# ScalarE's spare logarithms of a two-layer graph network, served in three groups between the last units' own logarithms and roots

## The chip, the core and the metric

The kernel runs on one core of a Trainium2 chip. The metric is the device time of one execution in microseconds (us), as the median of several executions. TensorE multiplies matrices, VectorE and ScalarE work elementwise, GpSimd issues the gathers, and SyncE issues the plain transfers. Each engine works through its own list of instructions in order and meets the others only at semaphores.

## What is computed

Two message-passing layers over 6250 nodes of 128 channels and 100000 edges, sorted by receiver, with a residual and a normalisation behind each:

```
x = layernorm(x + L0(x, edge_weight, src, dst))
x = layernorm(x + L1(x, edge_attr_3, edge_weight, src, dst))

L0: h = x @ W_lin.T
    ef = (softplus(basis(r) @ Wf1 + bf1) - log 2) @ Wf2 + bf2
    agg = segment_sum(h[src] * ef, dst)
    out = (softplus(agg @ Wm1 + bm1) - log 2) @ Wm2 + bm2
L1: w = three small matrices with silu between them, from the edge length
    messages of scalars and vectors from w, the sender's row and the direction
    out = segment_sum(messages, dst) @ W_out
```

The softplus is made of an exponential and a logarithm, and the inverse root of a normalisation of a logarithm and an exponential, all on ScalarE.

## The kernel before

**Edges.** The padded 100352 edges are cut into 196 halves of 512 (`halves`). For each half GpSimd issues four indirect gathers of 128 sender rows (L479) into one of four slots of `sent`; it may fill a slot again once the message of four halves before is made. TensorE makes the filter of the half (L833, L835), VectorE multiplies it with the gathered rows (L1226 in layer 0; L1242 to L1261 in layer 1) and builds one-hot rows of the receivers (L1187), TensorE sums the messages into a window of 128 nodes (L848), and VectorE adds that window to `sums` (L1200). In a step `h` of a layer's loop VectorE treats the message of half `h - 4` and the window of half `h - 6`. In layer 1 the filter of a pair of halves starts with a product (L904), a Silu on ScalarE (L735), a second product (L912) and a second Silu (L742).

**Nodes.** The 6250 nodes are cut into 13 units, of which the first 12 have 512 nodes and the last has 106. The first eleven (`early`) get all their edges before the end of layer 0 and are finished inside its loop. The last two (`late`, units 11 and 12; `b` and `c` in `finish0`) can only be finished once layer 0 is through. A unit's finish is: a product (L927), the capping of its values on VectorE (`cap_unit`, L1323), exponential and logarithm on ScalarE (`unit_soft_log`, L648 and L650), a maximum on VectorE (`max_unit`, L1330), a second product with the features added (L833, L835, L932), statistics (L1339, L1343), the inverse root on ScalarE (`root`, L657 and L660), normalising (L1350), a transposition (L947, L1363) and the product that gives the rows of layer 1's table (L956, L1368). SyncE stores those rows (L589). `finish0` does this for the two late units and for what remains of unit 10 (`a`). GpSimd begins layer 1's gathers when the last store has landed, and VectorE clears the second half of `sums` at the same signal (L1578).

**The spare service.** TensorE and VectorE hold a second branch for edges that aren't sorted, which isn't taken with these inputs. ScalarE has no branch: one straight list serves both. Behind the late units' logarithms and roots stand 13 logarithms for the other branch (`unit_soft_log(dense0_any, u)`), `all_roots(dense0_any)` (L666, L669) and the load of the table of Silu (L728), and only then layer 1. In the sorted branch these spare instructions work on buffers that nobody needs any more, released by increments of `dense0_any["capped"]` that VectorE gives (L1390). The buffers `unit_soft` are the same ones, two in turn, that the units themselves use. VectorE waits for `dense0_any["inverse"]`, the end of the spare service, before it enters layer 1.

Of the kernel before, what the change touches and what calls it, by code (L numbers as in the profile page):

```python
# [160 lines left out]
def fixed_unit(number, nodes):  # L161
    if number < 0 or number * UNIT_TILES * P >= nodes:
        return None
    left = nodes - number * UNIT_TILES * P
    tiles = min(UNIT_TILES, -(-left // P))
    assert tiles == 1 or left >= tiles * P
    return Unit(number, tiles, min(P, left))
# [34 lines left out]
def build(nc, x, src, dst, edge_attr, edge_weight, W_lin, Wf1, bf1, Wf2, bf2, Wm1, bm1, Wm2, bm2,  # L202
# [4 lines left out]
    halves = iterations * SLOTS  # L207
# [5 lines left out]
    units = [fixed_unit(u, nodes) for u in range(last_unit + 1)]  # L213
    complete = complete_after(edges, nodes, halves)
    early = [u for u in units if complete[u.rel] < halves]
    late = units[len(early):]
    assert len(early) >= 2 and len(late) == 2
    width = tiles * P + P
    all_windows = width // WINDOW
    assert chans == P and pairs <= P and all_windows % 2 == 0  # L220
# [94 lines left out]
    inverse = sb("inverse", [P, len(units), UNIT_TILES])  # L315
# [51 lines left out]
    dense0, dense0_any = dense_sems("den0"), dense_sems("any0")  # L367
# [18 lines left out]
    def ways_at(h):  # L386

        return h.rel - 8 if h.counter.eng is None and 8 <= h.rel < 8 + 14 else None

    def early_at(n):  # L390

        return next((u for u in early if complete[u.rel] == n), None)
# [214 lines left out]
    def _(act):  # L607
# [36 lines left out]
        def unit_soft_log(sm, u):  # L644

            wait(act, sm["capped"], u.upto())
            tile_ = unit_soft[u.slot][:, 0:u.cols]
            a.activation(tile_, tile_, ACT.Exp).then_inc(sm["soft_e"], 1)  # L648
            wait(act, sm["soft_e"], u.upto())
            a.activation(tile_, tile_, ACT.Ln, scale=0.5, bias=half_const[:, :])\  # L650
                .then_inc(sm["soft_l"], 1)
# [65 lines left out]
        act.wait_ge(s_weights, 1)  # L717
        all_halves(iterations, layer0, 4)

        for u in late:  # L720
            unit_soft_log(dense0, u)
        for u in late:
            root(dense0, u)

        for u in units:
            unit_soft_log(dense0_any, u)
        all_roots(dense0_any)
        a.preload_act_table_set("silu_and_others")  # L728
# [360 lines left out]
    def _(dve):  # L1089
# [230 lines left out]
        def cap_unit(sm, u, source):  # L1320

            wait(dve, sm["first"], u.upto())
            v.tensor_scalar(unit_soft[u.slot][:, 0:u.cols], source[:, 0:u.cols], bm1_c, EXP_CAP,  # L1323
                            ALU.add, ALU.min).then_inc(sm["capped"], 1)

        def max_unit(sm, u, source):

            wait(dve, sm["soft_l"], u.upto())
            wait(dve, sm["second"], u.upto(2))
            v.scalar_tensor_tensor(out=unit_hid[u.slot][:, 0:u.cols], in0=source[:, 0:u.cols],  # L1330
                                   scalar=bm1_s, in1=unit_soft[u.slot][:, 0:u.cols], op0=ALU.add,
                                   op1=ALU.max).then_inc(sm["hidden"], 1)

        def statistics(sm, u, source):

            rows = slice(0, u.rows)
            wait(dve, sm["second"], u.upto())
            for t in range(u.tiles):
                last = v.bn_stats(stats[rows, u.slot, t, :], source[rows, t, :])  # L1339
            last.then_inc(sm["stats"], 1)  # L1340
            wait(dve, sm["stats"], u.upto())
            for t in range(u.tiles):
                last = v.bn_aggr(mean_var[rows, u.rel, t, :], stats[rows, u.slot, t, :])  # L1343
            last.then_inc(sm["moments"], 1)
# [26 lines left out]
        def clear_sums(u):  # L1371

            end = width if u is units[-1] else u.rel * UNIT_TILES * P + u.cols
            v.memset(sums[:, 0, u.rel * UNIT_TILES * P:end], 0.0)
# [6 lines left out]
        def finish0():  # L1381

            a, b, c = early[-1], late[0], late[1]
            cap_unit(dense0, b, bank[0])
            cap_unit(dense0, c, bank[1])
            normed_unit(a, quads[3])
            max_unit(dense0, b, bank[0])
            max_unit(dense0, c, bank[1])
            for u in units:
                dve.sem_inc(dense0_any["capped"], 1)  # L1390
            copy_turned(dense0, a, bank[3])
            statistics(dense0, b, quads[6])
            statistics(dense0, c, quads[7])
            copy_rows(dense0, a, quads[3])
            normed_unit(b, quads[6])
            normed_unit(c, quads[7])
            copy_turned(dense0, b, bank[0])
            copy_turned(dense0, c, bank[1])
            copy_rows(dense0, b, quads[6])
            copy_rows(dense0, c, quads[7])  # L1400
            for u in units:
                dve.sem_inc(dense0_any["moments"], 1)
            for u in late:
                clear_sums(u)

        def units_any():

            output_weights()
            dve.wait_ge(dense0["soft_l"], len(units))
            dve.wait_ge(dense0["inverse"], len(units))  # L1410
            for u in units:
                cap_unit(dense0_any, u, bank[0])
                max_unit(dense0_any, u, bank[0])
                statistics(dense0_any, u, quads[6])
                save_unit(dense0_any, u, quads[6])
            dve.wait_ge(dense0_any["inverse"], 1)
            for u in units:
                dve.wait_ge(dense0_any["saved"], len(units))
                normalise(u, lambda t: row_tile(u, t), inverse_all, dense0_any["normed"])
                copy_turned(dense0_any, u, bank[0])  # L1420
                copy_rows(dense0_any, u, quads[6])
                clear_sums(u)
# [17 lines left out]
        def layer0(h, base):  # L1440
            if ways_at(h) is not None and 1 <= ways_at(h) < 7:
                copy_way(ways_at(h) - 1)
            if ways_at(h) == 9:
                lengths()
            if ways_at(h) == 12:
                unit_directions()
            if h.rel == 24:
                output_weights()
            b1, b2, b4, b6 = (h.before(i) for i in (1, 2, 4, 6))
            if b1.real():  # L1450
                cap0(b1)
            if b4.real():
                one_hots(b4, L0)
                msg0(b4)
            if b6.real():
                add_window(L0, b6, 1, base)
            if b2.real():
                soft0(b2)
            u = early_at(h.rel - 8)
            if u is not None:  # L1460
                cap_unit(dense0, u, bank[3])
            u = early_at(h.rel - 9)
            if u is not None:
                max_unit(dense0, u, bank[3])
                clear_sums(u)
            u = early_at(h.rel - 10)
            if u is not None:
                statistics(dense0, u, quads[3])
            u = early_at(h.rel - 11)
            if u is not None and u is not early[-1]:  # L1470
                normed_unit(u, quads[3])
            u = early_at(h.rel - 12)
            if u is not None and u is not early[-1]:
                copy_turned(dense0, u, bank[3])
            u = early_at(h.rel - 13)
            if u is not None and u is not early[-1]:
                copy_rows(dense0, u, quads[3])
# [57 lines left out]
        def layer0_any(h):  # L1535
            if ways_at(h) == 0:
                for part in range(6):
                    copy_way(part)
            if ways_at(h) == 9:
                lengths()  # L1540
            if ways_at(h) == 13:
                unit_directions()
            cap0(h)
            soft0(h)
            msg0(h)
            every_window(L0, every[0], h, 1)
# [14 lines left out]
        with dve.Else():  # L1561
            steps[0] = own_steps
            copy_turn(dstT)
            for k in range(all_windows):
                last = v.tensor_scalar(windows_iota[:, k * WINDOW:(k + 1) * WINDOW], iota[:],
                                       float(k * WINDOW), None, ALU.add)
            then(last)
            for u in units:
                dve.sem_inc(dense0["capped"], 1)
                dve.sem_inc(dense0["moments"], 1)  # L1570
            for q in range(2):
                dve.sem_inc(every[0]["window"][q], 1)
                dve.sem_inc(every[0]["added"][q], 1)
            for_halves(dve, iterations, layer0_any, 0, range(2, 6))
            units_any()
# [47 lines left out]
```

## Time and profile before

| | |
|---|---|
| median of 3 runs | 2057.03 us (2056.96 to 2058.91) |
| profiled execution | 2045.77 us, span 2044.0 us |
| TensorE busy | 1784.7 us (87%) |
| GpSimd busy | 1496.7 us (73%) |
| VectorE busy | 1409.2 us (69%) |
| ScalarE busy | 635.8 us (31%) |
| mean granted TensorE clock | 0.872 |

The busy shares are means over the whole span: layer 0 takes its first half and layer 1 its second, and the change lies in the 30 us between them. The granted clock is a share of full speed: 1.00 is 2.4 GHz and 0.50 is 1.2 GHz. The profiled execution is 11.3 us shorter than the median of the timed ones.

### The profile page before, as it was taken

The page shows a single profiled execution, that of the slowest core. Times are in us where ns is not written, and L with a number is a line of the kernel's source. Part 1 is how long each engine was busy: PE and PEld are TensorE (multiplying, and loading weights), DVE is VectorE, ACT ScalarE, POOL GpSimd, SP SyncE. Part 2 cuts the span into 40 slices and gives each one's busy share as a digit, 9 for nine tenths or more (in the row PEclk, how much of TensorE's full clock was granted, in tenths as well). Part 3 has the DMA queues.
Part 4 walks back from the last instruction along what each step waited for, and adds up shares of the span by engine and source line. Part 5 has one row for each costly group of instructions (what it writes and reads, how often), then busy time and mean ns, then how long its engine had stood idle before and what let it go on. Part 6 is the DMA issues. An engine that isn't in the chain of part 4 may idle for free.

```text
span 2044.0 us, 30183 instructions
## 1 busy us (share of the span) xinstructions
PE 1784.7 (87%) x10130; PEld 1340.0 (66%) x10130; DVE 1409.2 (69%) x3184; ACT 635.8 (31%) x951; POOL 1496.7 (73%) x1610
## 2 busy tenths in 40 slices
PE   4877777877888778787869999999999999999997
PEld 4655665655666556565637777777766777777776
DVE  4785555656566666666647687687777777777876
ACT  4554443444444444444241111121121111112211
POOL 5777777777777777777647777777777777777774
PEclk8878778888788898889869898899899899889989
DMA  7322222222222232222311222222222222222232
GB/s 207 100 81 80 83 77 83 81 79 80 80 80 80 80 84 80 81 79 81 108 46 53 56 58 57 57 57 57 57 58 57 57 57 57 57 57 57 57 102 53
DMA packets 99487, 150.69 MB, mean 74 GB/s; under 512 B 33916, under 2 KB 59174, under 8 KB 99230
## 3 DMA queue, kind: packets, MB, share of 16 engines
q0 software_dynamic: 50656, 103.11, 18.7%
q1 hardware_dynamic: 48336, 43.56, 7.0%
q10 hardware_dynamic: 336, 2.01, 0.3%
q8 instruction: 87, 1.43, 0.3%
q14 instruction: 72, 0.59, 0.1%
HBM read 135.33 MB, written 13.21 MB: 73 GB/s over the span
## 4 chain that ended last, share of the span: by engine, by line
POOL 44%; PE 33%; issue 15%; DVE 2%; DMA 2%; ACT 1%; SPq 1%; DVEq 0%; POOLq 0%; ACTq 0%
POOL sent L479 44%; PE bank L848 15%; PE bank L833 7%; PE bank L912 3%; PE bank L904 3%; PE bank L835 2%; PE bank L1018 1%; PE bank L932 1%; DMA sent<-up_table,senders 1%; DMA radial_embedding<-basis 0%; ACT unit_in L650 0%; DMA x_sb<-in_x 0%; ACT unit_in L648 0%; DMA basis<-near_lengths 0%; PE bank L795 0%
## 5 line engine op out<-in xcount | busy, mean ns | idle before, releaser
L479 POOL DMA_INDIRECT sent<-up_table,senders x784 | 739.8, 944 | 267.7 <-issue 234.4
L479 POOL DMA_INDIRECT sent<-h_table,senders x784 | 739.9, 944 | 258.7 <-issue 237.8
L848 PE MATMUL bank<-onehot,msg 128*128 128x128 f32 x4704 | 732.7, 314 | 4.2 <-DVE msg L1261 3.2
L848 PEld LDWEIGHTS bank<-onehot,msg 128*128 128x128 f32 x4704 | 651.1, 219 | 116.2 <-issue 104.0
L833 PE MATMUL bank<-Wf_sb,hid 128*128 128x128 f32 x1568 | 258.6, 316 | 179.7 <-DVE msg L1226 178.0
L833 PEld LDWEIGHTS bank<-Wf_sb,hid 128*128 128x128 f32 x1568 | 227.1, 223 | 205.2 <-DVE msg L1226 201.8
L1226 DVE TENSOR_TENSOR msg<-bank,sent 128x512 f32<-128x512 f32 x196 | 135.4, 691 | 310.7 <-issue 251.2
L833 PEld LDWEIGHTS bank<-w_sb,h 64*128 64x128 f32 x1568 | 191.4, 189 | 170.6 <-issue 127.3
L1187 DVE TENSOR_TENSOR onehot<-relT,bank 128x512 f32<-128x512 f32 x392 | 265.9, 678 | 8.8 <-PE bank L848 6.2
L689 ACT ACTIVATE soft<-soft 128x512 f32<-128x512 f32 x196 | 122.9, 627 | 444.5 <-DVE soft L1207 444.4
L1200 DVE TENSOR_TENSOR sums<-sums,bank 128x128 f32 (+1 forms) x392 | 136.6, 348 | 165.7 <-PE bank L848 161.4
L833 PE MATMUL bank<-w_sb,h 64*128 64x128 f32 x1568 | 229.2, 287 | 11.0 <-DVE msg L1261 10.8
L742 ACT ACTIVATE h<-bank,cols 128x512 f32<-128x512 f32 x98 | 67.3, 687 | 426.2 <-PE bank L912 426.2
L735 ACT ACTIVATE h<-bank,cols 128x512 f32<-128x512 f32 x98 | 67.3, 687 | 370.3 <-PE bank L904 370.3
L835 PE MATMUL bank<-bias,ones_bf 3*128 3x512 bf16 x405 | 166.3, 411 | 0.0
L1242 DVE TENSOR_TENSOR dots<-sent,bank 128x384 f32<-128x384 f32 x196 | 108.5, 554 | 76.7 <-DMA sent<-up_table,senders 71.8
L885 PE MATMUL bank<-basis,Wf_sb 50*128 50x256 f32 x784 | 146.9, 507 | 13.9 <-ACT basis L682 13.9
L1207 DVE TENSOR_SCALAR soft<-bank,cols 128x512 f32<-128x512 f32 x196 | 145.0, 740 | 13.7 <-PE bank L885 8.6
L1216 DVE SCALAR_TENSOR_TENSOR hid<-bank,cols,soft 128x512 f32<-128x512 f32 x196 | 145.8, 744 | 9.8 <-ACT soft L691 9.8
L691 ACT ACTIVATE soft<-soft,half_const 128x512 f32<-128x512 f32 x196 | 141.4, 721 | 6.4
L885 PEld LDWEIGHTS bank<-basis,Wf_sb 50*128 50x128 f32 x784 | 86.0, 236 | 63.3 <-issue 39.1
L912 PE MATMUL bank<-h,w_sb 128*128 128x512 f32 x196 | 117.6, 685 | 9.4 <-ACT h L735 9.4
(140 smaller groups left out, 1399.9 us busy)
## 6 DMA issues: line engine op xcount, KB each, us to landing
basis<-in_edge_weight SPq DMA_DIRECT2D x196, 100.0 KB
sent<-h_table,senders POOLq DMA_INDIRECT x784
sent<-up_table,senders POOLq DMA_INDIRECT x784
basis<-near_lengths SPq DMA_DIRECT2D x196, 16.0 KB
radial_embedding<-basis SPq DMA_DIRECT2D x196, 16.0 KB
emb_in<-radial_embedding SPq DMA_DIRECT2D x98, 32.0 KB
x_sb<-in_x SPq DMA_DIRECT2D x12, 256.0 KB, 7.2
h_table<-h SPq DMA_DIRECT2D x12, 256.0 KB, 4.2
```

The source lines that it names most:

```text
L479: pool.indirect_dma_start(sent[:, n % SLOTS, j, :], None, table, bass.IndirectOffsetOnAxis(pick, 0))\
L691: a.activation(tile_, tile_, ACT.Ln, scale=0.5, bias=half_const[:, :])\
L833: t_.matmul(out_bank[0:rows, j, :], lhs(j), weight, start=(j == 0), stop=False, skip_group_check=True)
L835: return t_.matmul(out_bank[0:rows, 0:n_tiles, :], ones_bf[:, 0:rows], bias3[:, which:which + 1, :].broadcast_to([3, n_tiles, P]), start=F ...
L848: last = t_.matmul(ps[:, k, :], msg[:, p, j, k * P:(k + 1) * P], onehot[:, p, j, :], start=(j == 0), stop=(j == HALF_CHUNKS - 1))
L885: last = t_.matmul(filtA[q.slot][:, cs], Wf1_sb[rows, :], basis[rows, q.pair_slot, cs], start=True, stop=True, skip_group_check=True)
L912: t_.matmul(bank[1][:, :], w1_sb[:], h1[:, g, :], start=True, stop=True)\
L1187: v.tensor_tensor(onehot[:, p], by_chunk(relT, h).rearrange("p (j a) -> p j a", a=1) .broadcast_to([P, HALF_CHUNKS, WINDOW]), numbers[p].r ...
L1200: v.tensor_tensor(here, here, ps[:, 0:outputs, :], ALU.add).then_inc(sm["added"], 1)
L1207: v.tensor_scalar(soft[:, p, :], filtA[h.slot][:, :], bf1_c, EXP_CAP, ALU.add, ALU.min)\
L1216: v.scalar_tensor_tensor(out=hid[:, p, :], in0=filtA[h.slot][:, :], scalar=bf1_s, in1=soft[:, p, :], op0=ALU.add, op1=ALU.max)\
L1226: v.tensor_tensor(msg[:, p, :, 0:P], filtB[0], sent[:, h.slot], ALU.mult)\
```

## The change

ScalarE's 13 spare logarithms are no longer one block behind the late units' roots. `served` cuts the units into 4, 3 and 6. The first four spare logarithms stand ahead of the late units' own logarithms, the next three between these and the late units' roots, and the last six behind the roots, where `all_roots` and the table load still follow. The sum of the work is the same.

As the spare logarithms overwrite the buffers of the units, VectorE orders them with new increments and waits. In step 199 of layer 0 it releases the first four; `finish0` begins with a wait until these four are done; behind the late units' maxima it waits for its own maxima and then gives nine increments where there were thirteen. The other branch gets increments and waits to match, and its `lengths()` comes two steps earlier; none of that runs with sorted edges.

```
+    served = units[:4], units[4:7], units[7:]
...
         all_halves(iterations, layer0, 4)
 
+        for u in served[0]:
+            unit_soft_log(dense0_any, u)
         for u in late:
             unit_soft_log(dense0, u)
+        for u in served[1]:
+            unit_soft_log(dense0_any, u)
         for u in late:
             root(dense0, u)
-
-        for u in units:
+        for u in served[2]:
             unit_soft_log(dense0_any, u)
         all_roots(dense0_any)
...
         def finish0():
 
             a, b, c = early[-1], late[0], late[1]
+            dve.wait_ge(dense0_any["soft_l"], len(served[0]))
             cap_unit(dense0, b, bank[0])
             cap_unit(dense0, c, bank[1])
             normed_unit(a, quads[3])
             max_unit(dense0, b, bank[0])
             max_unit(dense0, c, bank[1])
-            for u in units:
+            dve.wait_ge(dense0["hidden"], len(units))
+            for u in served[1] + served[2]:
                 dve.sem_inc(dense0_any["capped"], 1)
             copy_turned(dense0, a, bank[3])
...
+            if h.rel == halves + 3:
+                for u in served[0]:
+                    dve.sem_inc(dense0_any["capped"], 1)
             u = early_at(h.rel - 10)
```

## Rows read from the trace of the kernel before

**Rows 1.** The waits of GpSimd over the whole span: total us, times, longest.
```profile
POOL sent L479 <- DVE msg L1261: 9.4, 14, 4.5
```

**Rows 2.** Timeline of GpSimd in layer 1: start, us, instruction, [idle before <-releaser].
```profile
1041.12 0.94 POOL L479 DMA_INDIRECT sent<-up_table,senders  x1 [23.89 <-DMA up_table<-sums]
...
1062.04 0.94 POOL L479 DMA_INDIRECT sent<-up_table,senders  x1 [1.23 <-DVE msg L1261]
...
1076.24 0.94 POOL L479 DMA_INDIRECT sent<-up_table,senders  x1 [4.52 <-DVE msg L1261]
...
2023.75 0.94 POOL L479 DMA_INDIRECT sent<-up_table,senders  x1 [0.30 <-issue]
```

**Rows 3.** Chain of work that ended last, between the layers: start, us, what.
```profile
1047.92 0.25 ACT inverse_all L669
...
1048.18 1.28 ACT L728
...
1049.48 0.69 ACT h L735
...
1050.22 2.07 PE bank L912 x2
```

**Rows 4.** Timeline of VectorE from step 199 into layer 1.
```profile
1020.11 0.69 DVE L1226 TENSOR_TENSOR msg<-bank,sent 128x512 f32<-128x512 f32 x1 [1.93 <-PE bank L848]
...
1023.92 0.99 DVE L1323 TENSOR_SCALAR unit_in<-bank,cols 128x512 f32<-128x512 f32 x2 [1.22 <-PE bank L927]
...
1031.18 0.69 DVE L1368 TENSOR_SCALAR sums<-bank 128x512 f32<-128x512 f32 x1
1031.79 1.68 DVE L1350 TENSOR_SCALAR x_sb<-bank,mean_var,inverse 128x128 f32<-128x128 f32 x5
...
1042.33 5.39 DVE L1578 MEMSET sums<- 128x6400 f32 x1 [3.36 <-issue]
1049.53 0.69 DVE L1187 TENSOR_TENSOR onehot<-relT,bank 128x512 f32<-128x512 f32 x1 [1.81 <-issue]
```

**Rows 5.** Timeline of ScalarE: the last root, the spare service's first and eighth instruction.
```profile
1031.58 0.20 ACT L660 ACTIVATE inverse<-inverse 106x1 f32<-106x1 f32 x1
1031.69 0.61 ACT L648 ACTIVATE unit_in<-unit_in 128x512 f32<-128x512 f32 x1
...
1036.15 0.72 ACT L650 ACTIVATE unit_in<-unit_in,half_const 128x512 f32<-128x512 f32 x1
```

**Rows 6.** The 13 increments of L1390: duration min/median/max, first and last start.
```profile
L1390 DVEq EVENT_SEMAPHORE  x13: 21/21/21, 1026.7 to 1027.8; - x13
```

**Rows 7.** Timeline of TensorE: a unit's second product in layer 0, then `finish0`.
```profile
1009.63 1.16 PE L833 MATMUL bank<-Wf_sb,hid 128*128 128x128 f32 x8 [2.44 <-DVE msg L1226]
...
1011.14 2.07 PE L833 MATMUL bank<-Wm_sb,unit_in 128*128 128x128 f32 x8
...
1015.55 1.92 PE L848 MATMUL bank<-onehot,msg 128*128 128x128 f32 x8
...
1022.75 1.33 PE L927 MATMUL bank<-sums,Wm_sb 128*128 128x512 f32 x4 [0.48 <-DVE sums L1200]
1026.23 0.66 PE L947 MATMUL bank<-ident,x_sb 128*128 128x128 f32 x4 [2.15 <-DVE x_sb L1350]
1026.92 1.16 PE L833 MATMUL bank<-Wm_sb,unit_in 128*128 128x128 f32 x8
...
1029.29 0.38 PE L833 MATMUL bank<-Wm_sb,unit_in 128*106 128x128 f32 x2
...
1030.09 1.06 PE L956 MATMUL bank<-W_up_sb,unit_T 128*128 128x128 f32 x8
...
1039.55 2.06 PE L904 MATMUL bank<-emb_in,w_sb 16*128 16x512 f32 x2 [2.76 <-issue]
```

**Rows 8.** Windows: stretch, us, busy of PE, PEld, DVE, ACT, POOL, granted clock, DMA.
```profile
1011.00:1018.00 7.00, 6.96 (x24) 5.17 (x24) 3.77 (x14) 0.51 (x2) 4.72 (x5) 0.51 0.23 47
1018.00:1035.00 17.00, 10.52 (x63) 7.47 (x63) 10.30 (x32) 5.93 (x14) 0.00 (x0) 1.00 0.10 20
```

More of the change, by code:

```diff
@@ L217, in build @@
     assert len(early) >= 2 and len(late) == 2
+    served = units[:4], units[4:7], units[7:]
+    assert 7 < len(early)
     width = tiles * P + P
@@ L718, in _ @@
         all_halves(iterations, layer0, 4)
+        for u in served[0]:
+            unit_soft_log(dense0_any, u)
         for u in late:
             unit_soft_log(dense0, u)
+        for u in served[1]:
+            unit_soft_log(dense0_any, u)
         for u in late:
             root(dense0, u)
-        for u in units:
+        for u in served[2]:
             unit_soft_log(dense0_any, u)
@@ L1383, in finish0 @@
             a, b, c = early[-1], late[0], late[1]
+            dve.wait_ge(dense0_any["soft_l"], len(served[0]))
             cap_unit(dense0, b, bank[0])
@@ L1388, in finish0 @@
             max_unit(dense0, c, bank[1])
-            for u in units:
+            dve.wait_ge(dense0["hidden"], len(units))
+            for u in served[1] + served[2]:
                 dve.sem_inc(dense0_any["capped"], 1)
@@ L1408, in units_any @@
             output_weights()
-            dve.wait_ge(dense0["soft_l"], len(units))
-            dve.wait_ge(dense0["inverse"], len(units))
+            dve.wait_ge(dense0["soft_l"], len(early))
+            dve.wait_ge(dense0["inverse"], len(early))
             for u in units:
@@ L1413, in units_any @@
                 max_unit(dense0_any, u, bank[0])
+                if u is served[0][-1]:
+                    for _ in late:
+                        dve.sem_inc(dense0["capped"], 1)
+                    dve.wait_ge(dense0["soft_l"], len(units))
+                if u is served[1][-1]:
+                    for _ in late:
+                        dve.sem_inc(dense0["moments"], 1)
+                    dve.wait_ge(dense0["inverse"], len(units))
                 statistics(dense0_any, u, quads[6])
@@ L1463, in layer0 @@
             if u is not None:
+                assert h.rel < halves + 3
                 max_unit(dense0, u, bank[3])
                 clear_sums(u)
+            if h.rel == halves + 3:
+                for u in served[0]:
+                    dve.sem_inc(dense0_any["capped"], 1)
             u = early_at(h.rel - 10)
@@ L1538, in layer0_any @@
                     copy_way(part)
-            if ways_at(h) == 9:
+            if ways_at(h) == 7:
                 lengths()
@@ L1567, in _ @@
             then(last)
-            for u in units:
+            for u in early:
                 dve.sem_inc(dense0["capped"], 1)
```

## Prediction

> **What bounds the kernel now.** I read the shares of the page first. No engine is full, TensorE comes nearest, and the chain of work that ended last changes between GpSimd and TensorE, so the shares don't say which of them sets the end. The waits of GpSimd do [rows 1]. In the whole of layer 1 it waits for a message 14 times and 9.4 us in sum, and the timeline shows the two waits that count, of 1.23 and 4.52 us, at the 17th and the 25th gather [rows 2]. The other twelve hold 9.4 - 1.23 - 4.52 = 3.7 us, 0.3 each, which is the pause that GpSimd makes between any two gathers (0.30 in the last row of the group). So it works without a break from 1076 us to its last gather at 2023.75. From the first gather to the last are 982.6 us; 783 steps of 1.249 us make 977.7, and the rest is what those two waits add to the usual pause: 0.93 + 4.22 = 5.15 us. Layer 1 therefore ends when GpSimd ends. Its end moves with two things: when its first gather starts, and how much of these 5.15 us stays.
>
> The first gather, at 1041.12, waits for the stores of the table, the last thing that `finish0` leads to [rows 2]. The two waits come from the other side. The chain of waits between the layers runs over ScalarE [rows 3]: the spare service ends at 1048.17, the table of Silu is loaded by 1049.47, the first Silu starts at 1049.48, and TensorE's second product at 1050.22. The first messages come late by this, and GpSimd, which by then has filled all four slots, stands.
>
> **The change, part by part.** Nothing is added on ScalarE; 13 spare logarithms stand in other places. Seven of them leave the stretch between the late roots and layer 1. A full pair of exponential and logarithm takes 1.27 us in a row: the spare service's first instruction starts at 1031.69 and its eighth, the fourth logarithm, at 1036.15 and lasts 0.72, so four pairs take 5.2 us from start to end.
>
> *The first four.* VectorE releases them in step 199, behind the window of half 193. Its increments don't wait for the arithmetic ahead of them: the 13 increments of L1390 start at 1026.7, before the maxima ahead of them end, and go 0.09 us apart [rows 6]. In step 199 VectorE was held by the message of half 195 until 1020.11 [rows 4], so I put the first increment at 1020.4. Four pairs then end at 1020.4 + 5.2 = 1025.6. `finish0` begins with the wait for them, where it capped unit 11 at 1023.92 before [rows 4]: 1.7 us later. If the increments came as early as the message, it would be 1.4; if they came only behind the window's addition, at 1021.0, it would be 2.3. Behind the waiting cap stand, on VectorE, unit 10's normalising, both maxima and everything up to the table's rows, and TensorE and SyncE wait for these. So the whole of `finish0`, the stores, GpSimd's first gather and the clearing of `sums` move by this. Before step 199 nothing moves; the 0.37 us of the four increments lies in VectorE's waits for TensorE.
>
> *The three in the middle.* They start once the maxima are done and take 3.9 us. The late roots wait for TensorE's second product and the statistics anyway. Unit 11's normalising started at 1031.79, behind the copy of unit 10's rows at 1031.18 [rows 4], which waits for TensorE and moves with the rest. I cost the three at nothing; without that cover they would put 0.2 us on it. The wait for the maxima ahead of nine increments in place of thirteen gives about as much as it takes, and the copy behind it has room: nothing.
>
> *TensorE's clock.* Between the first products of the late units and unit 10's transposition TensorE is idle for 2.15 us at full clock [rows 7]. The wait makes that 1.7 us longer, 3.9 us. The stretch before shows what may follow: after 2.44 us of idleness ahead of 1009.63 the granted clock was 0.51 from 1011 to 1018, and a group of eight products took 2.07 us instead of 1.16 [rows 7, 8]. The stretch of `finish0` had 1.00 [rows 8]. If the clock falls behind the longer pause, the second products of the late units and unit 10's last product lie in it. Unit 10's second product with its features took 1015.55 - 1011.14 = 4.4 us at half clock, and unit 11's 1029.29 - 1026.92 = 2.4 at full: 2.0 us more. The rest up to unit 10's last product, 1.9 us at full clock, would become some 3.4: 1.5 us more. All of this is on the path to the table. The price is so between 0 and 3.5; I take 2.7, as the clock may come back before the last of these products. The Trainium skill, "TensorE: Matmul & The Clock Gate", section "What's actually happening", says that throttled is the default, that activity releases it, and that the gate's phase doesn't start with the kernel. By that the fall is likely, and its moment may differ from run to run; the rows here show falls behind such pauses, and no run yet shows this pause.
>
> *GpSimd's early waits.* With 1.7 + 2.7 = 4.4 us on `finish0`, TensorE's first product of layer 1 goes from 1039.55 to 1043.95 and ends at 1046.0 [rows 7]. ScalarE's last root ended at 1031.78 [rows 5], and from there to the end of the table load at 1049.47 [rows 3] went 17.7 us; with seven pairs of 1.27 less they are 8.8. The root ends 4.4 us later, at 1036.2, and ScalarE is ready at 1045.0. So the first Silu starts when the product is there, at 1046.1, and no longer when ScalarE is free: 3.4 us earlier than 1049.48. The gathers start 4.4 us later. Against the gathers the messages gain 7.8 us, and 4.22 are enough to make the longer wait vanish; 3.6 us are left over. VectorE must be ready for the first message too. Its clearing of `sums` goes to 1046.7 and lasts 5.39 [rows 4], so its one-hot rows start between 1052.1 and 1053.9 (the 1.81 us of idleness behind the clearing gone or still there). Before, GpSimd had its first message 12.6 us behind the first Silu (1062.04 and 1049.48), by TensorE's products; now that is at 1046.1 + 12.6 = 1058.7, and VectorE keeps at least 4.8 us from its first one-hot rows to there, where it had 12.5. I take that as enough, as its one operation shown takes 0.69 us and a message is some seven of such a size or smaller. The full 5.15 us go.
>
> **The sum.** 1.7 + 2.7 - 5.15 = -0.7 us. The end behind GpSimd's last gather stays as it is. The profiled execution goes from 2045.77 to 2045.1, and as the median is 11.3 us above it for reasons that this trace doesn't show, I carry the difference over: 2057.03 - 0.7 = 2056.3. A measurement of this kernel can tell some 0.2% from no change, 4.1 us. The change takes a visible stall away and pays it back nearly whole at the table.
>
> **Rivals.**
>
> *The clock holds.* The pause of 3.9 us falls so that the fall comes late or not at all. Then `finish0` costs 1.7 alone, and the sum is 1.7 - 5.15 = -3.4 us: 2053.6. For it speaks that the pause of 2.15 us at 1026.23 had no fall behind it; against it, that one of 2.44 had one. It would still lie within 0.2%.
>
> *The stall stays (slower).* GpSimd's wait at the 25th gather is for the third message, which needs the first window to be summed. If VectorE is the late one in its place, or TensorE takes longer over its first products at half clock, nothing comes off, and the table's delay stands alone: up to 1.7 + 3.5 = 5.2 us, 2062.2, with nothing taken off. It decides when the messages gain less than some 4 us against the gathers instead of 7.8. VectorE, which keeps 4.8 us of its 12.5, is the place; but the 3.6 us left over at the longer wait would have to be used up first. Halfway it gives some 2059.
>
> *More was lost in the timed executions.* They are 11.3 us longer than the profiled one. If part of that is more waiting of GpSimd for messages in the first halves, or if TensorE sets layer 1's pace there, what counts is that the messages come 3.4 us earlier, and 6.1 with the clock held (its product then ends at 1043.3), and every microsecond of lost wait beyond the 5.15: 2051 to 2053.6. For it: nothing else in this trace is as sensitive at the start. Against: GpSimd's pace looks the same in all parts of layer 1, and 11 us may lie in layer 0.
>
> **Chances.** Forecast 0.55; clock holds 0.17; stall stays 0.11; more was lost 0.17. The forecast and the held clock are within 0.2%, but for some of their spread; the stall that stays is over it in most of its range, the last one in about its better half. Faster 0.19, same 0.68, slower 0.13. The forecast's own range is 2054.5 to 2058. The range reaches into both outer cases: 2051.5 to 2060.5.
>
> **What the profile after should show.** Four spare pairs on ScalarE from 1020.4 (right if the first exponential starts before 1021), `finish0`'s first cap at about 1025.6, a pause of TensorE of about 3.9 us and half clock behind it (a second product of unit 11 that takes 4.4 us and not 2.4), the first gather at 1045.5 (1042.8 if the clock holds), the first Silu released by TensorE and no longer by the table load, and no wait of GpSimd over 0.3 us. The first gather much later than 1046, or a wait of several us for a message still there, would make the prediction wrong on the slow side; a first gather as early as before, on the fast side.

## The result and the profile after

The changed kernel takes 2050.14 us in the median of 6 executions (2048.73 to 2056.81), the kernel before 2057.09 (2056.05 to 2059.84, 6 executions). The ratio is 0.9968 with a 95% interval of 0.9953 to 0.9983: 0.3% faster, some 7 us, where I had forecast 0.7 us. The measured median lies 1.4 us below the range and beyond the 0.2% that I had given as the border of no change.

The profiled execution of the changed kernel says the opposite at first sight. It took 2056.81 us, 11 us more than the profiled execution of the kernel before, and of the six it is the slowest. Its waits of GpSimd, for the whole span (total us, times, longest), answer to [rows 1]:

```profile
POOL sent L481 <- DMA up_table<-sums: 26.8, 1, 26.8
...
POOL sent L481 <- DVE msg L1266: 20.7, 32, 2.4
```

There were 14 waits for messages and 9.4 us; now 32 and 20.7. The wait of 4.52 us at the start of layer 1 has gone, but not every early wait, as I had forecast: before 1200 us seven are left, 5.5 us in sum and 1.2 at most. The rest, 15.2 us, lies behind 1200 us. TensorE also holds more of the chain of work that ended last (share of the span by engine, in the page of the kernel before and in that of the changed one), though this share differs between executions of one kernel as well: 29 to 39% in three further profiles of the kernel before.

```profile
POOL 44%; PE 33%; issue 15%; DVE 2%; DMA 2%; ACT 1%; SPq 1%; DVEq 0%; POOLq 0%; ACTq 0%
...
PE 47%; POOL 35%; issue 13%; DVE 3%; DMA 2%; SPq 0%; ACT 0%; DVEq 0%; ACTq 0%
```

The passage between the layers, by the timeline of the changed kernel, answers to [rows 3, 4, 7]:

```profile
1027.39 0.98 DVE L1328 TENSOR_SCALAR unit_in<-bank,cols 128x512 f32<-128x512 f32 x2 [2.22 <-PE bank L932]
...
1029.71 0.66 PE L952 MATMUL bank<-ident,x_sb 128*128 128x128 f32 x4 [2.22 <-DVE x_sb L1355]
...
1045.61 0.94 POOL L481 DMA_INDIRECT sent<-up_table,senders  x1 [26.81 <-DMA up_table<-sums]
...
1046.44 0.69 ACT L740 ACTIVATE h<-bank,cols 128x512 f32<-128x512 f32 x1 [0.83 <-PE bank L909]
```

The first gather comes at 1045.61 (forecast 1045.5) and the first Silu at 1046.44, released by TensorE (forecast 1046.1, by TensorE). But the cap that opens `finish0` comes at 1027.39 (forecast 1025.6); it was held by TensorE's product (`PE bank L932`) and not by the four logarithms, and TensorE's pause before unit 10's transposition is 2.22 us and not 3.9. The right time of the first gather came out of two wrong steps. What was off had to be the picture of the kernel before.

### The profile page after: what moved, and what is told of

Read it like the earlier page. It is cut to its first block, busy times and chain, and to the rows that moved or that the text cites. A ratio compares the mean times of both kernels' runs of the same rounds, so it can differ in the third digit from the quotient of the medians.

```text
span 2055.0 us, 30184 instructions
## 1 busy us (share of the span) xinstructions
PE 1813.6 (88%) x10130; PEld 1359.9 (66%) x10130; DVE 1410.7 (69%) x3184; ACT 635.9 (31%) x951; POOL 1497.0 (73%) x1610
## 3 DMA queue, kind: packets, MB, share of 16 engines
q0 software_dynamic: 50656, 103.11, 18.7%
## 4 chain that ended last, share of the span: by engine, by line
PE 47%; POOL 35%; issue 13%; DVE 3%; DMA 2%; SPq 0%; ACT 0%; DVEq 0%; ACTq 0%
POOL sent L481 35%; PE bank L853 21%; PE bank L838 11%; PE bank L917 5%; PE bank L909 5%; PE bank L840 3%; PE bank L1023 1%; PE bank L937 1%; DMA sent<-up_table,senders 1%; PE bank L890 0%; DMA x_sb<-in_x 0%; DMA radial_embedding<-basis 0%; DMA basis<-near_lengths 0%; PE bank L800 0%; DVE onehot L1192 0%
## 5 line engine op out<-in xcount | busy, mean ns | idle before, releaser
L853 PE MATMUL bank<-onehot,msg 128*128 128x128 f32 x4704 | 745.6, 318 | 8.7 <-DVE msg L1266 4.7
L853 PEld LDWEIGHTS bank<-onehot,msg 128*128 128x128 f32 x4704 | 662.3, 222 | 120.1 <-issue 107.9
L1212 DVE TENSOR_SCALAR soft<-bank,cols 128x512 f32<-128x512 f32 x196 | 145.2, 741 | 16.5 <-PE bank L890 11.3
L917 PE MATMUL bank<-h,w_sb 128*128 128x512 f32 x196 | 124.4, 723 | 1.6 <-ACT h L740 1.6
```

The source lines that it names most:

```text
L853: last = t_.matmul(ps[:, k, :], msg[:, p, j, k * P:(k + 1) * P], onehot[:, p, j, :], start=(j == 0), stop=(j == HALF_CHUNKS - 1))
L917: t_.matmul(bank[1][:, :], w1_sb[:], h1[:, g, :], start=True, stop=True)\
L1212: v.tensor_scalar(soft[:, p, :], filtA[h.slot][:, :], bf1_c, EXP_CAP, ALU.add, ALU.min)\
```

## The experiments

Theory G was that of the prediction: GpSimd sets the end, so its first gather and its early waits count. Theory T was the rival: TensorE sets the pace wherever its clock is at half, so what counts is how early the first messages come. The first four kernels ran beside 35 executions of the kernel before, with a median of 2057.63 and a spread from 2049.76 to 2062.97. Each has 12 executions, and each interval reaches 3 us to either side of its ratio, so differences of 1 or 2 us between two of these kernels are not resolved by their times.

**after_again**, the changed kernel unaltered:

> The changed kernel once more, to see how far executions of it differ. Theory G (GpSimd's unbroken gathers set layer 1's end, as predicted): 3 us or less below the kernel before. Theory T (stretches at half clock make TensorE slower than the gathers, GpSimd stands again and again, so what counts is how early the first messages of layer 1 come): some 7 us below, as measured, and a profile in which GpSimd waits for messages in several stretches of layer 1, at places that differ from the first profile.

Measured: 2052.11 (12 executions, 2048.77 to 2058.88), ratio 0.9982 (0.9967 to 0.9997). The gain is there again, if smaller: 5.5 us by the medians, 3.7 by the ratio, which is not taken from the two medians alone. A sign of T is there as well: behind 1200 us its GpSimd waits 24 times and 13.7 us, most of it between 1700 and 1900 us (10.0), where the first profile has most between 1400 and 1700 (8.2). Together with the six of the result, 18 executions have a median of 2050.7. A single execution of either kernel can lie 5 us and more from its median.

**gather_late**:

```diff
         pool.wait_ge(s_table, 16 * len(units))
+        for k in range(4):
+            g.memset(windows_iota[:, k * 1024:(k + 1) * 1024], 0.0)
         gather(L1, v_dram)
```

> The changed kernel with four fills of unused space, some 4 us, on GpSimd between the table's landing and its first gather of layer 1; ScalarE and TensorE unchanged. Theory G: the end moves with the first gather, +3.5 to +4 us on the changed kernel, so about 2054. Theory T: messages start as before and have room against the gathers, so 0 to +1 us.

Measured: 2053.21 (2050.2 to 2061.86), ratio 0.9984 (0.997 to 0.9999), 1.1 us above after_again with overlapping intervals. The fills took 3.63 us and the first gather came at 1050.05. Its wait for the messages before 1200 us was one of 0.3. T's small cost fits the medians better than G's 3.5 us, but with 3 us to either side neither is ruled out. One way in which a late start of the gathers could be partly made up for is that GpSimd then waits less for messages (5.3 us from the first gather to the last beyond the 977.7, against 7.3 in after_again); two profiles don't show that it is so.

**silu_late**:

```diff
         a.preload_act_table_set("silu_and_others")
+        for k in range(6):
+            a.activation(windows_iota[:, k * 512:(k + 1) * 512], unit_hid[0][:, :], ACT.Copy)
```

> The changed kernel with six copies of 128x512, some 3.5 us, on ScalarE behind the table load and ahead of the first Silu. Theory G: the messages had 3.6 us to spare against the gathers, so 0 to +1 us. Theory T: the end moves with the first Silu, +2.5 to +3.5 us.

Measured: 2051.63 (2048.7 to 2060.84), ratio 0.9975 (0.996 to 0.999), no loss to be seen against after_again. The copies took 3.23 us and the first Silu came at 1049.93. That speaks for G's reserve and against T in its pure form. The profile is a weaker test than it was meant to be: its first gather was late too, at 1047.90, so the Silu stood 2.0 us behind it, where after_again has 0.45.

**no_spare**, which leaves out the 13 spare logarithms of the branch for unsorted edges:

```diff
-        for u in served[0]:
-            unit_soft_log(dense0_any, u)
...
-            dve.wait_ge(dense0_any["soft_l"], len(served[0]))
```

> The changed kernel without any spare logarithm (the service of the branch for unsorted edges is left out, the roots of it stay) and without the wait ahead of finish0. The table is as early as in the kernel before, and the first Silu is released by TensorE at about 1041.7. Theory G: 5 us below the kernel before, that is 2052. Theory T: the messages come some 8 us earlier than before, so 8 us or more below, 2049 or less.

Measured: 2049.35 (2046.99 to 2061.24), ratio 0.9965 (0.995 to 0.998), 2.8 us below after_again, with intervals that overlap. By the medians the changed kernel has most of what the spare logarithms could give back at all. In its profile TensorE released the first Silu, as expected, at 1043.75, and the first gather came at 1042.85; `finish0` ran at full clock there, as in the first profile of the kernel before.

So neither theory was borne out as it was written: by the medians the two delays of 3 to 4 us cost about 1 us and nothing. The open question was why the kernel before, whose profiled execution took 2045.77 us, had taken 2049.76 or more in all 41 others. The next runs were for profiles: theory E puts the difference into GpSimd's early waits, theory L into its late ones.

**before_p1, before_p2, before_p3, after_p3**, both kernels unaltered:

> The kernel before again, for its profile: its first profile (2045.77) lies below all of its 41 timed executions. Theory E (early waits): a usual execution has more than 5.15 us of GpSimd's waits between 1040 and 1200, 8 us or more, as TensorE's clock falls again during its catching up, and about as much behind 1200 as the changed kernel's two profiles (6.6 and 7.6). Theory L (late waits): early waits of some 5 us as before, and the difference to the changed kernel sits behind 1400.

> As before_p1, a further profile of the kernel before. Theory E: over 8 us of GpSimd's waits before 1200. Theory L: some 5 us there, and more than the changed kernel's 6.6 and 7.6 us behind it.

> As before_p1, a third further profile of the kernel before. Theory E: over 8 us of GpSimd's waits before 1200. Theory L: some 5 us there, and more than the changed kernel's 6.6 and 7.6 us behind it.

> A further profile of the changed kernel. Both theories: first gather at about 1046, waits of GpSimd of 2 us or less before 1200; theory L: fewer of them behind 1400 than in the kernel before.

Measured: 2057.4, 2061.97 and 2059.63 for the kernel before, 2048.39 for the changed one. GpSimd's waits from 1041 to 1200 us in before_p1:

```profile
POOL sent L479 <- DVE msg L1261: 4.4, 2, 4.1
```

in before_p2:

```profile
POOL sent L479 <- DMA up_table<-sums: 27.6, 1, 27.6
POOL sent L479 <- DVE msg L1261: 10.2, 4, 4.5
```

in before_p3:

```profile
POOL sent L479 <- DVE msg L1261: 10.7, 7, 4.0
```

in the changed kernel's first profile:

```profile
POOL sent L481 <- DVE msg L1266: 5.5, 7, 1.2
```

in after_again:

```profile
POOL sent L481 <- DVE msg L1266: 1.1, 2, 0.8
```

and in after_p3:

```profile
POOL sent L481 <- DVE msg L1266: 0.6, 2, 0.3
```

With 0.3 us per wait taken off, which GpSimd pauses anyway, the kernel before loses 3.8, 9.0 and 8.6 us there, the changed one 3.4, 0.5 and 0.0. In the mean that is 7.1 against 1.3, a gain of 5.8 us where the first profile had 5.15 to give. Theory E is right in two profiles of three. Behind 1200 us, counted in the same way, the changed kernel waits more, not less (7.7, 6.5 and 0.1 us against 4.3, 3.0 and 0.1), so theory L is out. In the mean these late waits give 2.3 of the 5.8 us back (4.8 against 2.5).

The second half of the answer is the passage itself. The windows of before_p2 and of after_p3 (stretch, us, busy of PE, PEld, DVE, ACT, POOL, granted clock, DMA) show the same clock:

```profile
1008.00:1021.00 13.00, 9.39 (x59) 6.88 (x57) 6.21 (x18) 1.34 (x4) 8.13 (x9) 1.00 0.27 50
1022.00:1034.00 12.00, 8.74 (x26) 6.09 (x27) 5.12 (x13) 1.92 (x4) 0.00 (x0) 0.50 0.01 1
```

```profile
1008.00:1021.00 13.00, 10.53 (x70) 8.08 (x68) 7.29 (x19) 1.85 (x4) 8.19 (x9) 1.00 0.29 50
1022.00:1034.00 12.00, 8.67 (x26) 6.08 (x27) 5.13 (x13) 10.10 (x17) 0.00 (x0) 0.50 0.01 1
```

TensorE is at 1.2 GHz through the whole start of `finish0`, in both of these profiles, where [rows 8] had 1.00. The fall stands behind a pause that I had not looked at, since no fall followed the 1.07 us that it lasted in the first profile: in before_p2 TensorE waits 4.26 us for the last message of layer 0. Of the twelve profiles without added products ten have a pause of 2.9 to 4.3 us there and a stretch at half clock behind it; the two with a pause of 1.07 and 1.37 us, the first profile and that of no_spare, have the full clock. In those two a stretch at half clock shortly before had made TensorE late, so that it had less time to stand: in the first profile it ended the window before at 1020.08, just ahead of the last message at 1020.11, and in before_p2 at 1018.55, with the message at 1021.78. before_p2 and after_p3 are so a pair with the same clock and the same time of the last message, which in the passage differs in the change alone. The timeline of before_p2:

```profile
1017.39 1.16 PE L848 MATMUL bank<-onehot,msg 128*128 128x128 f32 x8
...
1021.78 0.69 DVE L1226 TENSOR_TENSOR msg<-bank,sent 128x512 f32<-128x512 f32 x1 [3.87 <-issue]
...
1022.81 2.05 PE L848 MATMUL bank<-onehot,msg 128*128 128x128 f32 x8 [4.26 <-DVE sums L1200]
...
1025.34 2.46 PE L927 MATMUL bank<-sums,Wm_sb 128*128 128x512 f32 x4 [0.48 <-DVE sums L1200]
1027.45 0.99 DVE L1323 TENSOR_SCALAR unit_in<-bank,cols 128x512 f32<-128x512 f32 x2 [2.17 <-PE bank L927]
...
1046.19 0.94 POOL L479 DMA_INDIRECT sent<-up_table,senders  x1 [27.62 <-DMA up_table<-sums]
...
1055.08 0.69 ACT L735 ACTIVATE h<-bank,cols 128x512 f32<-128x512 f32 x1
```

and of after_p3:

```profile
1022.06 0.63 ACT L650 ACTIVATE unit_in<-unit_in 128x512 f32<-128x512 f32 x1 [4.08 <-DVEq L1484]
1022.39 0.28 DVE L1205 TENSOR_TENSOR sums<-sums,bank 128x128 f32 x1
...
1026.55 0.72 ACT L652 ACTIVATE unit_in<-unit_in,half_const 128x512 f32<-128x512 f32 x1
1027.53 0.98 DVE L1328 TENSOR_SCALAR unit_in<-bank,cols 128x512 f32<-128x512 f32 x2 [2.24 <-PE bank L932]
...
1046.16 0.94 POOL L481 DMA_INDIRECT sent<-up_table,senders  x1 [27.53 <-DMA up_table<-sums]
1046.99 0.69 ACT L740 ACTIVATE h<-bank,cols 128x512 f32<-128x512 f32 x1 [0.81 <-PE bank L909]
```

The four spare logarithms run from 1022.06 to 1027.27, and the cap, which TensorE's product holds until 1027.45 in the kernel before, starts at 1027.53: 0.08 us later. The first gather is 0.03 us earlier. The first Silu is 8.1 us earlier, and that is the whole difference in the passage. (The two executions are 13.6 us apart; 9.0 of them are early waits, 2.9 late ones, and the late ones differ as much among profiles of one kernel.) This is theory H: at half clock TensorE's own products hide the first group. Four more kernels tested it, beside 31 executions of the kernel before with a median of 2057.04.

**first_8**, with `served = units[:8], units[8:9], units[9:]`:

> The changed kernel with groups of 8, 1 and 4 in place of 4, 3 and 6. Theory H (in a usual execution TensorE is at half clock before finish0, and its first products of the late units end at about 1027.4; the first four spare logarithms, from 1022 to 1027.3, are hidden behind them and cost nothing): eight last until 1032.4, so the first cap comes at 1032.4 and the first gather of layer 1 at 1051, 5 us later than in the changed kernel, and the time is 5 us above it, 2056. Theory S (as predicted, the first group stands on the table's path from its start): with four it already costs 1.7 to 2.3 us, with eight 6.9.

Measured: 2055.35 (11 executions, 2053.22 to 2062.15), ratio 0.9993 (0.9978 to 1.0008). By the medians that is 4.6 us above the changed kernel, where H had 5. With eight the cover runs out. In its profile GpSimd's wait and `finish0`'s first cap are:

```profile
POOL sent L481 <- DMA up_table<-sums: 32.3, 1, 32.3
...
1034.95 0.99 DVE L1328 TENSOR_SCALAR unit_in<-bank,cols 128x512 f32<-128x512 f32 x2 [7.10 <-ACT unit_in L652]
```

GpSimd stood 32.3 us for the table where it stood 27.5 in after_p3, 4.8 us more for four further pairs of 1.27 us each, 5.1. The cap now waits for ScalarE. It comes 10.6 us behind the last message (1024.35), where after_p3 has 5.75: 4.85 us more. So the next four pairs are not hidden. That alone doesn't part the theories, as S has the same 5 us between four and eight; that the first four are hidden rests on the pair above, where S had 1.7 to 2.3 us.

**moved_2**, with `served = units[:1], units[1:2], units[2:]`:

> The changed kernel with groups of 1, 1 and 11: two spare logarithms leave the stretch behind the roots, not seven. Theory H with early waits: first gather as in both kernels at 1046 to 1048, first Silu 2.5 us earlier than the usual 1055, GpSimd's waits before 1200 2.5 us shorter than the usual 7 or 8, time 2 to 3 us below the kernel before. If the gain had another source than the waits that ScalarE's lateness causes, this would be nearer to the whole gain or to none.

Measured: 2053.3 (2048.76 to 2059.68), ratio 0.9988 (0.9973 to 1.0002), 3.7 us below the kernel before in the medians. Its first gather came at 1044.84 and its first Silu, behind the table load, at 1050.42; GpSimd's waits before 1200 us were 4.8 us by the count above, which is 2.3 less than the 7.1 of the kernel before, where H had 2.5. Two logarithms of seven give a part of the gain, as they should if it comes by way of ScalarE's lateness. The time's interval takes in 1 and is too wide to give the part a size.

**warm_after**:

```diff
+        def keep_busy(n):
+            for _ in range(n):
+                t_.matmul(quads[6][:, 0, :], ident[:], Wm1_sb[:], start=True, stop=True)
...
+                if b.rel == halves - 1:
+                    keep_busy(20)
                 window_sums(L0, b, 1)
...
             first_unit(dense0, c, bank[1])
+            keep_busy(12)
             turn_new(dense0, a, bank[3])
```

> The changed kernel with 32 products that nobody reads on TensorE, 20 in its pause before the last window of layer 0 and 12 in its pause before unit 10's transposition. Theory H: the clock stays at 2.4 GHz or comes back in finish0; TensorE no longer hides the four logarithms, the first cap comes at about 1027, and what is gained is the second products' half clock: first gather 1 to 3 us earlier, time 1 to 3 us below the changed kernel. If the clock is not what makes the first profile of the kernel before differ from the usual one, no gain or a loss.

Measured: 2048.32 (7 executions, 2047.37 to 2049.39), ratio 0.9962 (0.9949 to 0.9975): the fastest kernel of the study, and the one with the narrowest spread. It is 2.4 us below the changed kernel's 18 executions, with an interval that still overlaps after_again's. Its windows show the full clock where the two above had the half:

```profile
1008.00:1021.00 13.00, 12.89 (x93) 10.61 (x92) 6.53 (x19) 1.54 (x4) 7.55 (x8) 1.00 0.24 47
1021.00:1037.00 16.00, 11.80 (x80) 9.24 (x79) 9.74 (x30) 13.98 (x26) 0.00 (x0) 1.00 0.06 16
```

GpSimd stood 25.7 us for the table, 1.8 less than in after_p3. `finish0`'s first cap was now held by the logarithms:

```profile
1026.50 0.99 DVE L1336 TENSOR_SCALAR unit_in<-bank,cols 128x512 f32<-128x512 f32 x2 [2.94 <-ACT unit_in L652]
```

**warm_before**, the same 32 products in the kernel before:

> The same 32 products in the kernel before. Theory H: finish0 becomes as fast as in the first profile, first gather at 1042 to 1043 and first Silu at 1050.5 to 1051.5, each some 4 us earlier than usual; as both move together the early waits stay at 5 to 8 us, and the time is some 4 us below the kernel before. Otherwise no gain.

Measured: 2053.51 (2048.57 to 2059.53), ratio 0.9991 (0.9977 to 1.0005), 3.5 us below the kernel before in the medians, though the interval of the ratio takes in 1. Its waits from 1041 to 1200 us:

```profile
POOL sent L479 <- DMA up_table<-sums: 24.5, 1, 24.5
POOL sent L479 <- DVE msg L1269: 11.1, 10, 4.4
```

The wait for the table is 3.1 us shorter than in before_p2 and equal to no_spare's, and the early waits stay: both ends of the passage moved together, as expected (first gather 1042.85, first Silu 1050.87). Its first cap was held by TensorE:

```profile
1025.27 0.99 DVE L1331 TENSOR_SCALAR unit_in<-bank,cols 128x512 f32<-128x512 f32 x2 [1.22 <-PE bank L932]
```

warm_before and warm_after are a second pair, both at full clock in `finish0`. Behind the last message (1021.47 and 1020.98) the cap comes 3.80 us without the change and 5.52 with it. So at full clock the first four logarithms do cost 1.7 us, just what I had put on them. The early waits go from 8.1 to 1.7 us, and the time is 5.2 us lower with the change, with intervals that don't overlap (0.9949 to 0.9975 and 0.9977 to 1.0005).

## Why the prediction was wrong

*What bounds the kernel.* Right in kind: in every profile the last gather comes 978 us and the sum of these waits, early and late, behind the first, within half a microsecond (1.4 in first_8; in the changed kernel's first one 1045.6 + 977.7 + 11.1 = 2034.4, where the trace has 2034.0), and the end follows 20 to 24 us later. Wrong in degree: I read in one execution that GpSimd works without a break from 1076 us on. In most of the others it waits for messages again behind 1200 us, for up to 7.7 us. That may dampen what a microsecond at the start is worth; the medians of gather_late and silu_late would fit it, but their intervals are too wide to show it.

*The first four* were the step that failed, together with the clock term below: I charged 1.7 + 2.7 = 4.4 us of delay of the table to the change. I put 1.7 us on the table for the four; measured in the pair at half clock they cost 0.08 at the cap and nothing at the gather. The start of the logarithms was right: 1020.4 was worked out as 0.3 us behind the message of half 195, and they start 0.28 behind it (1022.06 and 1021.78). Their length was right too (5.2 us). What was wrong was the time at which `finish0` would have capped unit 11 without them. It is 3.8 us behind that message in the first profile and 5.7 in before_p2, as TensorE's last window and first products take 2.05 and 2.46 us there in place of 1.13 and 1.33. The bound from below, 1.4 us, was no bound, because it used the same row. The 1.7 us are right for an execution at full clock, as the pair of warm_before and warm_after shows (3.80 and 5.52); what failed was taking the clock of one profile for the usual one.

*TensorE's clock.* The 2.7 us were charged to the change, as the price of a longer pause. The half clock is there, but in the kernel before just as well, behind an earlier pause of 4.26 us; so it cancels. Its size was about right: from the cap to the first gather went 17.2 us in the first profile and 18.7, 20.7 and 20.8 in before_p2, before_p1 and before_p3, so 1.5 to 3.6 more. It stood on the wrong side of the comparison. The rule of the Trainium skill that I cited, "TensorE: Matmul & The Clock Gate", section "What's actually happening", had the hint in it: if the gate's phase is not tied to the kernel, the kernel before has its own falls, and one profile shows one draw of them. The four profiles of the kernel before bear out that much, with granted clocks from 1027 to 1034 us of 1.00, 0.74, 0.50 and 0.50. Whether the gate's phase had a part in it no run shows, as the pause ahead differed too (1.07 us and 2.9 to 4.3).

*The three in the middle* were costed at nothing and cost nothing: the gather of after_p3 is as early as that of before_p2.

*GpSimd's early waits.* Right in kind, and the reserve was there; 5.15 us was one draw of a quantity that was 3.8, 9.0 and 8.6 in the three further profiles. The gain in the mean of three is 7.1 - 1.3 = 5.8. Not every early wait went, though I had written that the full 5.15 would: the changed kernel's three profiles keep 3.4, 0.5 and 0.0.

*The sum.* At the start of layer 1 it is 0 + 0 - 5.8 instead of 1.7 + 2.7 - 5.15. What the prediction had no term for are the late waits, which give 2.3 us back, so by waits alone 3.5 are left. The last three profiles of the kernel before and the three of the changed one lie 6.8 us apart in the mean. Of that 3.5 are the waits; 1.6 are the first gathers (1047.7 and 1046.1), which no two profiles with equal clock show and which the clock alone can make, as the changed kernel's passage in silu_late took no less from cap to gather than that of before_p3 (21.5 and 20.8); 1.4 lie behind the last gather, and 0.3 is what the count of the waits leaves out. Three profiles on each side don't tell how much of the late waits, the 1.6 and the 1.4 is luck. So a gain of 4 to 7 us is measured, the early waits are its largest term, and an exact split stays open.

*The rivals.* "More was lost in the timed executions" had 0.17 and came nearest, with 2051 to 2053.6 (the measured 2050.14 lies below that too): its condition, that the 11.3 us between the profile and the median hid more waiting at the start, is what happened in two of three further profiles. I had the number in front of me and carried it over as a constant. The profiled execution was lower than all 41 timed ones of its own kernel, which was reason enough not to take its durations as the usual ones.

## What to carry to other kernels

Compare the profiled execution's time with the timed ones before any of its rows is used. Where it lies outside of them, every margin read from it (who comes last at a wait, how long a pause is, whether a group of instructions is hidden) is a margin of that execution. When work is moved in front of a wait, ask what else ends that wait and at which clock: at half clock TensorE hid 5.2 us of ScalarE's work, of which 1.7 stood on the path at full clock. Idle queues are a place to put spare service, up to the length of the cover, and a few products that nobody reads can pay for themselves in front of a short serial passage: they took 1.8 and 3.1 us off the wait for the table here, though for the kernel before the gain in time is not clear of the noise.

## What the runs showed of the hardware that was not expected

The kernel before, unaltered and on one core, took from 2048.21 to 2064.38 us in 73 executions here, and from 2045.77 to 2061.97 in its four profiled ones, with mean granted clocks of TensorE from 0.854 to 0.877 in all whose clock is on record. The spread within one kernel is so larger than the change's whole effect. Increments of a semaphore on VectorE's sequencer run ahead of the arithmetic queued before them: in after_p3 the four increments (L1484) ran from 1022.0 to 1022.3 and ScalarE's first spare exponential started at 1022.06, before the addition ahead of the increments did, at 1022.39. Products that nobody reads, issued into the wait for the last message, left the granted clock behind it at 1.00 in warm_after and warm_before, where ten other profiles had a stretch at half clock.
